# Output tiles issued before the verdict on the segment joints, with the running-sum term split between ScalarE and GpSimd

### What does this kernel compute?

```python
lstm_out = _lstm(x, W_ih, W_hh, b_ih, b_hh)
logits = jnp.einsum('bth,lh->btl', lstm_out, W_lin) + b_lin
g = jnp.argmax(logits, axis=-1)[..., None]
w = g * lstm_out
inc = jnp.cumsum(w, axis=1)
prefix = inc - w
suffix = inc[:, -1:, :] - inc
return 2.0 * lstm_out + prefix * fw_att + suffix * bw_att
...
h = h + _L0_ffn_ref(_layernorm(h, axis=-1), ...)
```

### What was edited?

The output phase moves into the block of the scan phase and runs ahead of the branch; `output_phase` is gone. The branch stands at the end of the three engines; when it is taken, the serial loop runs and the output is computed and stored again. The logits use the gate banks of PSUM. The column of ones that the scan reads lies in PSUM. ScalarE multiplies `inc` by `fw-bw` (`incs`), and GpSimd adds it. VectorE's `w`, `share` and `incs` have three buffers each, and the finished rows overwrite `inc`.

```diff
+            for n in range(N + 1):
+                if n < N:
+                    pool.wait_ge(twice_ready, n + 1)
+                    pool.wait_ge(share_ready, n + 1)
+                    pool.tensor_tensor(sums[:, cols(n)], sums[:, cols(n)], share[n % AHEAD][:], ALU.add)\
+                        .then_inc(weighted, 1)
+                if n >= 1:
+                    m = n - 1
+                    pool.wait_ge(weighted, m + 1)
+                    pool.wait_ge(incs_ready, m + 1)
+                    pool.tensor_tensor(sums[:, cols(m)], sums[:, cols(m)], incs[m % AHEAD][:], ALU.add)\
+                        .then_inc(part_sum, 1)
...
+            act.activation(p_ones[:, 0:1], ones[:, 0:1], ACT.Copy).then_inc(ones_ready, 1)
+            act.wait_ge(h_out[0], STEPS)
+            act.wait_ge(small_ready, 5)
+            for n in range(N + 1):
+                if n < N:
+                    act.activation(sums[:, cols(n)], hid[:, 0, cols(n)], ACT.Copy, scale=2.0).then_inc(twice_ready, 1)
+                    act.wait_ge(w_ready, n + 1)
+                    reach(act, weighted, n - AHEAD + 1)
+                    act.activation(share[n % AHEAD][:], w[n % AHEAD][:], ACT.Copy, scale=nfw[:, 0:1])\
+                        .then_inc(share_ready, 1)
+                if n >= 1:
+                    m = n - 1
+                    act.wait_ge(inc_ready, m + 1)
+                    reach(act, part_sum, m - AHEAD + 1)
+                    act.activation(incs[m % AHEAD][:], inc[:, cols(m)], ACT.Copy, scale=fmb[:, 0:1])\
+                        .then_inc(incs_ready, 1)
+            act.wait_ge(tot_ready, 1)
+            for n in range(N):
+                act.wait_ge(part_sum, n + 1)
+                act.activation(sums[:, cols(n)], sums[:, cols(n)], ACT.Identity, bias=totb[:, 0:1])\
+                    .then_inc(part_ready, 1)
 
             act.wait_ge(broken_ready, 1)
             with act.If(act.value_load(broken[0:1, 0:1], min_val=0, max_val=1) > 0):
...
-            pe.wait_ge(joint_step, 5)
-            pe.matmul(gp[0][0][0][:, 0:1], ones[:], holds[:], start=True, stop=True).then_inc(joint_sum, 1)
...
+            pe.wait_ge(small_ready, 5)
+            for h in range(HALVES):
+                pe.wait_ge(h_out[h], STEPS)
+            for n in range(N):
+                reach(pe, w_ready, n - AHEAD + 1)
+                logits(n).then_inc(logit_psum, 1)
+                if n == 1:
+
+                    pe.wait_ge(joint_step, 5)
+                    pe.matmul(p_part[3][:, 0:1], ones[:], holds[:], start=True, stop=True).then_inc(joint_sum, 1)
+            for n in range(N):
+                pe.wait_ge(part_ready, n + 1)
+                if n == 3:
+                    pe.wait_ge(broken_ready, 1)
+                reach(pe, rows_ready, n - 3)
+                turned(n).then_inc(part_psum, 1)
...
+            def summed(n):
+                start = inc[:, n * OUT - 1:n * OUT] if n else 0.0
+                return dve.tensor_tensor_scan(inc[:, cols(n)], p_ones[:, 0:1].broadcast_to([P, OUT]),
+                                              w[n % AHEAD][:], start, ALU.mult, ALU.add)
...
+            for n in range(N):
+                dve.wait_ge(logit_psum, n + 1)
+
+                reach(dve, share_ready, n - AHEAD + 1)
+                chosen(n).then_inc(w_ready, 1)
+                dve.wait_ge(w_ready, n + 1)
+                reach(dve, inc_ready, n)
+                summed(n).then_inc(inc_ready, 1)
+            dve.wait_ge(inc_ready, N)
+            dve.tensor_scalar(totb[:], inc[:, T - 1:T], bwt[:, 0:1], None, ALU.mult).then_inc(tot_ready, 1)
             dve.wait_ge(joint_sum, 1)
-            dve.tensor_scalar(broken[:], gp[0][0][0][0:1, 0:1], P - 0.5, None, ALU.is_lt).then_inc(broken_ready, 1)
+            dve.tensor_scalar(broken[:], p_part[3][0:1, 0:1], P - 0.5, None, ALU.is_lt).then_inc(broken_ready, 1)
+            dve.wait_ge(tot_ready, 1)
+            for n in range(N):
+                dve.wait_ge(part_psum, n + 1)
+                added(n).then_inc(rows_ready, 1)
 
             dve.wait_ge(broken_ready, 1)
             with dve.If(dve.value_load(broken[0:1, 0:1], min_val=0, max_val=1) > 0):
```

More of the change, by code:

```diff
@@ L842, in _, with scan_phase @@
                     dve.tensor_scalar(wvar[:], wmean[:, :, 1], LN_EPS, None, ALU.add).then_inc(wvar_ready, 1)
-def scan_phase(nc, keep, w_lin, b_lin, fw, bw, T):
-    xr, hid, ones = keep["xr"], keep["hid"], keep["ones"]
+def scan_phase(nc, keep, w_lin, b_lin, fw, bw, out, T):
+    xr, hid, ones, rows, ident = [keep[k] for k in ("xr", "hid", "ones", "rows", "ident")]
     xr_flat = xr.rearrange("p a h l k -> p a h (l k)")
@@ L876, in scan_phase, with cols, done_rows, out_rows @@
         first_sig = sb("first_sig", [P, 1])
+        OUT = 512
+        N = T // OUT
+        TILES = OUT // P
+        AHEAD = 3
+        totb = sb("totb", [P, 1])
+        w = [sb(f"w{i}", [P, OUT]) for i in range(AHEAD)]
+        share = [sb(f"share{i}", [P, OUT]) for i in range(AHEAD)]
+        incs = [sb(f"incs{i}", [P, OUT]) for i in range(AHEAD)]
+        inc = sb("inc", [P, T])
+        sums = sb("sums", [P, T])
+        def cols(n):
+            return slice(n * OUT, (n + 1) * OUT)
+        def done_rows(n):
+            return inc[:, cols(n)].rearrange("p (t d) -> p t d", d=P)
+        def out_rows(n):
+            return out[cols(n), :].rearrange("(t p) d -> p t d", p=P)
+        def res_rows(n):
+            return rows[:, n * TILES:(n + 1) * TILES, 0:P]
         gp = [[[ctx.enter_context(nc.psum_tensor(f"g{s}{h}{q}", [P, 512], F32)) for q in range(2)]
                for h in range(HALVES)] for s in range(2)]
+        p_logit = [gp[0][0][0], gp[0][0][1], gp[0][1][0]]
+        p_ones = gp[0][1][1]
+        p_part = [gp[1][0][0], gp[1][0][1], gp[1][1][0], gp[1][1][1]]
         def gates(s, half, pair):
@@ L923, in scan_phase @@
         solo_h = sem("solo_h")
+        solo_over = sem("solo_over")
+        ones_ready = sem("ones_ready")
+        logit_psum = sem("logit_psum")
+        w_ready = sem("w_ready")
+        inc_ready = sem("inc_ready")
+        tot_ready = sem("tot_ready")
+        twice_ready = sem("twice_ready")
+        share_ready = sem("share_ready")
+        incs_ready = sem("incs_ready")
+        weighted = sem("weighted")
+        part_sum = sem("part_sum")
+        part_ready = sem("part_ready")
+        part_psum = sem("part_psum")
+        rows_ready = sem("rows_ready")
+        stored = sem("stored")
+        again_logit = sem("again_logit")
+        again_w = sem("again_w")
+        again_step = sem("again_step")
+        again_part = sem("again_part")
+        again_psum = sem("again_psum")
+        again_rows = sem("again_rows")
+        again_stored = sem("again_stored")
         PARTS = ((1, 0), (0, 0), (0, 1))
@@ L956, in _ @@
                 sp.dma_start(dst[:], src).then_inc(small_in, 16)
+            for n in range(N):
+                sp.wait_ge(rows_ready, n + 1)
+                sp.dma_start(out_rows(n), done_rows(n)).then_inc(stored, 16)
+            sp.wait_ge(stored, 16 * N)
         @block.scalar
@@ L997, in _ @@
                             tanh_c(h, 1 - par, 1).then_inc(solo_tc, 1)
+                for n in range(N):
+                    act.wait_ge(again_rows, n + 1)
+                    act.dma_start(out_rows(n), done_rows(n)).then_inc(again_stored, 16)
+                act.wait_ge(again_stored, 16 * N)
         @block.tensor
@@ L1072, in _, with logits, turned @@
                 next_group(t)
-            pe.wait_ge(joint_step, 5)
-            pe.matmul(gp[0][0][0][:, 0:1], ones[:], holds[:], start=True, stop=True).then_inc(joint_sum, 1)
+            def logits(n):
+                for kc in range(HALVES):
+                    mm = pe.matmul(p_logit[n % AHEAD][:], wdiff[:, kc, :], hid[:, kc, cols(n)], start=(kc == 0),
+                                   stop=(kc == HALVES - 1))
+                return mm
+            def turned(n):
+                for t in range(TILES):
+                    mm = pe.transpose(p_part[n % 4][:, t * P:(t + 1) * P],
+                                      sums[:, n * OUT + t * P:n * OUT + (t + 1) * P], ident[:])
+                return mm
+            pe.wait_ge(small_ready, 5)
[13 more added lines that the diff above has]
+                turned(n).then_inc(part_psum, 1)
             pe.wait_ge(broken_ready, 1)
@@ L1096, in _ @@
                         last.then_inc(solo_gates, 1)
+                pe.wait_ge(solo_over, 1)
+                for n in range(N):
+                    reach(pe, again_w, n - AHEAD + 1)
+                    logits(n).then_inc(again_logit, 1)
+                pe.wait_ge(again_part, N)
+                for n in range(N):
+                    reach(pe, again_rows, n - 3)
+                    turned(n).then_inc(again_psum, 1)
         @block.vector
@@ L1158, in _, with chosen, added @@
             dve.tensor_reduce(holds[:], joint[:].rearrange(flat), AX.X, ALU.min).then_inc(joint_step, 1)
```

(50 more changed lines are left out.)

### What did one profiled run look like?

How to read it: one execution, slowest core, us unless ns; L and a number is a source line. 1 busy time by engine, 2 the same in 40 slices (tenths; PEclk the granted TensorE clock), 3 DMA queues, 4 the chain that set the end, 5 groups by cost and what they waited for, 6 DMA issues and landing times. The chain is left out here.

```text
span 698.6 us, 24803 instructions; the slowest of 8 cores (693.4 to 698.6 us)
## 1 busy us (share of the span) xinstructions
PE 618.6 (89%) x10364; PEld 564.1 (81%) x10364; DVE 497.0 (71%) x1587; ACT 358.3 (51%) x1197; POOL 268.7 (38%) x428
## 2 busy tenths in 40 slices
PE   0869999998789949999999999999999999997643
PEld 0758888887677739999999999999999999997213
DVE  3767888887447966676767676777777777777395
ACT  4466887884527963444444444444444444444233
POOL 2476878876815522222222222222222222222270
PEclk9998999999799969999999999999999999999786
DMA  8501111100000000000000000000000000000005
GB/s 184 164 17 31 32 31 32 31 16 2 1 1 0 2 1 2 4 3 3 4 4 3 3 3 3 4 3 3 3 3 3 4 4 3 3 3 2 3 0 136
DMA packets 12114, 13.18 MB, mean 19 GB/s; under 512 B 1624, under 2 KB 11230, under 8 KB 11744
## 3 DMA queue, kind: packets, MB, share of 16 engines
q1 hardware_dynamic: 12000, 11.56, 6.2%
HBM read 9.20 MB, written 2.36 MB: 17 GB/s over the span
## 5 line engine op out<-in xcount | busy, mean ns | idle before, releaser
L1039 PE MATMUL g<-hop,whh 128*128 128x72 f16 x5712 | 206.8, 198 | 1.8 <-DVE hop L1113 1.4
L1012 PE MATMUL g<-xr_words,wih 128*128 128x144 f16 x2880 | 204.9, 228 | 3.2 <-PEq L75 3.2
L1039 PEld LDWEIGHTS g<-hop,whh 128*128 128x128 f16 x5712 | 191.7, 100 | 14.2 <-DVE hop L1113 1.9
L1012 PEld LDWEIGHTS g<-xr_words,wih 128*128 128x128 f16 x2880 | 186.0, 99 | 3.6 <-issue 3.6
L964 ACT ACTIVATE gi<-g 128x144 f32<-128x144 f32 x240 | 70.3, 293 | 144.9 <-PE g L1039 143.8
L1108 DVE TENSOR_TENSOR_SCAN cpair<-fo,cpair 128x144 f32<-128x144 f32 x240 | 109.9, 458 | 10.6 <-ACT fo L967 2.3
L1103 DVE SCALAR_TENSOR_TENSOR cpair<-gi 128x72 f32<-128x72 f32 x240 | 53.3, 222 | 85.9 <-ACT gi L964 85.9
L894 POOL TENSOR_TENSOR hid<-fo,tc 128x72 f32<-128x72 f32 x128 | 49.7, 389 | 153.8 <-ACT tc L972 153.8
L972 ACT ACTIVATE tc<-cpair 128x72 f32<-128x72 f32 x240 | 64.3, 268 | 69.3 <-DVE cpair L1108 69.3
L894 POOL TENSOR_TENSOR warm_h<-fo,tc 128x72 f32<-128x72 f32 x112 | 42.8, 382 | 134.1 <-ACT tc L972 134.1
L1113 DVE SCALAR_TENSOR_TENSOR hop<-fo,tc 128x72 f16<-128x72 f32 x240 | 64.7, 270 | 13.1
(11 more groups left out here) (157 smaller groups left out, 760.5 us busy)
## 6 DMA issues: line engine op xcount, KB each, us to landing
xc<-x SPq DMA_DIRECT2D x16, 256.0 KB, 2.7
out<-done_rows SPq DMA_DIRECT2D x9, 256.0 KB, 4.0
xr_words<-w_hh SPq DMA_DIRECT2D x1, 1024.0 KB
xr_words<-w_ih SPq DMA_DIRECT2D x1, 1024.0 KB
wun_both<-w_spline SPq DMA_DIRECT2D x1, 768.0 KB
rows<-txt SPq DMA_DIRECT2D x2, 256.0 KB, 3.7
ekT_both<-w_ih SPq DMA_DIRECT2D x1, 512.0 KB
squares<-w_qkv SPq DMA_DIRECT2D x1, 384.0 KB, 6.1
```

The source lines that it names most:

```text
L1012: mm = pe.matmul(out, wih[:, wp, kc, m, :], xr[:, xp, kc, l0:l0 + GROUP, k0:k0 + S], start=(g == 0 and kc == 0 and (wp, xp) == PARTS[0]), ...
L1039: return pe.matmul(gates(s, half, m // 2)[:, m % 2, k, :], whh[:, part[0], kc, half * 4 + m, :], hop[:, par, part[1], kc, :], start=False, ...
```

### What were the times without the change?

| what | value |
|---|---|
| time, median of 3 | 700.32 us (699.77 to 700.49) |
| the profiled execution's own time | 700.53 us |
| its span | 698.6 us |
| busy: TensorE, VectorE, ScalarE, GpSimd | 618.6, 497.0, 358.3, 268.7 us |
| 648 to 653 us: busy TensorE, VectorE, ScalarE, GpSimd | 0.27, 0.15, 0, 0 us |
| 653 to 661 us: the same, and granted clock | 7.72, 2.59, 2.93, 1.53 us; 0.71 |
| 661 to 684 us: the same, and granted clock | 10.13, 21.93, 8.59, 16.16 us; 0.80 |
| 684 to 699 us: the same, and granted clock | 5.99, 6.15, 5.39, 0 us; 0.73 |
| 684 to 699 us: DMA share, rate | 0.61, 158 GB/s |

### What was expected?

GpSimd's additions were taken to bound the output stream. First store at 671.4 us plus 12.2 to the end gave a span of 683.6; 1.9 between span and time made 685.5, and 1 for the branch 686.5 us, range 682.5 to 692.

### Did it help?

Faster: a run takes 2.3% less time than it did.

The changed kernel takes 683.99 us against 700.32 us before: 16.3 us less, a ratio of 0.9767 with a 95% interval of 0.9744 to 0.9789.

The account below looks back on a forecast made before the run.

Parts of the forecast that it names:

- The start of the output: After the joint test's reduction: VectorE starts its output right behind it, near 647.65 us, 9.4 us sooner than before.
- VectorE's tile: In the output stream: VectorE's work falls to 0.75 + 1.27 us and gaps, about 2.15 us a tile.
- GpSimd bounds the stream: In the output stream: two GpSimd additions a tile, 1.28 plus 0.08 us each; 17 from 651.4 end near 674.5 us.
- PSUM ones free GpSimd: GpSimd's additions beside the scan take 1.28 us, not 2.16; if not, one 0.87 us stall per tile, time near 693.
- From the first store to the end: At the kernel's end: 12.2 us from first store issue, as before; from 671.4 this gives a span of 683.6 us.
- One us for the branch's code among the stores: At the kernel's end: the branch behind the rows hides mostly under the stores; 1 us added for code fetches.

### Why was the prediction right?

The kernel got 16.3 us faster because three things took place together, and each is measured. Beside each kernel, the kernel before was timed again on the same chip. Moving the output ahead of the verdict and the branch (with the one block and the three buffers that came with it) gave 6.0 us (693.2 against 699.3). With the scan's column of ones also read from PSUM it was 12.7 us (687.0 against 699.7), so that operand gave 6.7; put back to SBUF alone in the changed kernel it cost some 7 (689.9 against 699.3). With the scaling and adding of the running sum also handed to ScalarE and GpSimd it was 16.3 us (684.0 against 700.3), so this gave the last 3.6. The time from the last hidden values to the end, averaged over the cores, fell step by step from 53.0 to 46.4, 40.4 and 36.3 us. A single time is sure to a microsecond or two, so the steps are sizes and not exact shares.

- **The start of the output, forecast 9.4 us sooner.** It was 9.65 sooner: 647.42 against 657.07. The waits of the kernel before between the end of the joint test and VectorE's first output were 0.8 us for the verdict, 3.95 for the branch, at most 0.9 for the block boundary, and 3.8 for the first logit matmuls, at a granted clock of 0.50. The branch is the difference to the same kernel without it, which took 3.8 us less. This step holds.
- **VectorE's tile, forecast 2.15 us.** It took 1.96. I left a gap behind the scan, and the next mask-and-multiply starts 0.08 us before the scan's end.
- **GpSimd bounds the stream, at 1.28 plus 0.08 us an addition.** It is the slower of the two, but additions follow each other every 1.23 us, as one starts before the last has ended, and the last one ended at 671.93, not 674.5. This is the mis-sized term. It set the first store only through ScalarE, whose last scaled sum waited 0.71 us for a buffer; ScalarE began to add the total at 666.49, where I had 669.3. From there to the first store it took 2.7 us where I had 2.1, so the store went at 669.19, not 671.4.
- **PSUM ones free GpSimd.** This holds: additions beside a scan took 1.27 us, and 2.19 with the ones back in SBUF. For that case I had put the time near 693 us, 6.5 above the forecast. It took 689.9, which is 5.9 us above the changed kernel (some 7 when each is set against its own kernel before): the size was about right, and the base was 2.5 us too high.
- **From the first store to the end, 12.2 us.** It was 12.0.
- **One us for the branch's code among the stores.** The traces do not show it. TensorE's jump took 5.2 us but ended 1.5 us before the last store had landed, and with all branches left out the time from the first store to the end was 11.4 us in place of 11.6. The time of that kernel was another 1.3 us lower, within the noise, so that a cost of this size is not excluded.

In the profiled execution (683.1 us) the forecast was 3.4 us too high: 2.2 from the first store, 1.0 from the branch and 0.2 from the stores. The median execution was 0.9 us slower than this one, which brought it nearer to the forecast by chance.

What I had misjudged, and the time did not show, is how the parts add. I took the earlier start as a gain of its own. With it alone, only 6.0 us came through; beside the PSUM ones and the handed-over sum it was worth 9.7 (the kernel with those two alone took 6.6 us less than before). Alone, it let the scan and GpSimd's addition meet in the other order every second tile: the scan took 2.35 us in place of 1.27, and VectorE's tile went from 2.81 to 3.2 us. A contention that had stretched only GpSimd's additions, which had time to spare, fell on the bottleneck. It was the PSUM operand that removed it: with it VectorE's three operations took 2.50 us a tile.

The Trainium skill, page "SBUF — State Buffer", section "SBUF: two separate sides", states that a VectorE operation with two SBUF inputs and a GpSimd operation that reads SBUF exclude each other, and that whichever starts first keeps the shared ports while the other is blocked. The traces agree: scan 1.27 and addition 2.02 us when the scan was first, 2.35 and 1.26 us when both started at 653.38, and no stretch at all once one scan input lay in PSUM. In the rows the blocked one ends about 1.07 us after the other.

### What carries over to other kernels?

Where VectorE and GpSimd work side by side, look for VectorE operations with two SBUF inputs, a broadcast constant included, and try that constant in PSUM: here one operand was worth 6.7 us. Before moving work earlier, ask in which order two contending instructions will then meet, as the loss can pass from an idle engine to the one that bounds. A branch that everybody waits for is worth timing on each engine: here it took 3.53 us on TensorE, whose skipped body is the longest, and under 0.1 us on the others. Under the last stores it cost little or nothing.

### What was not expected of the hardware?

The granted clock at the start of the logits is not the same on all cores. In the changed kernel TensorE had been idle for 2.07 us on both of the cores below. The stretches are 643 to 645, 645 to 647 and 647 to 649 us, first core 5 and then core 3. Behind each length stand the busy us of TensorE's matmuls, its weight loads, VectorE, ScalarE and GpSimd with their counts, then the granted clock, the DMA share and GB/s:

```profile
643.00:645.00 2.00, 0.23 (x7) 0.10 (x4) 1.79 (x7) 1.41 (x8) 0.62 (x2) 1.00 0.00 0
645.00:647.00 2.00, 1.70 (x4) 0.87 (x5) 1.91 (x8) 0.29 (x1) 0.15 (x1) 1.00 0.03 8
647.00:649.00 2.00, 2.00 (x8) 0.95 (x6) 1.93 (x4) 0.80 (x2) 0.00 (x0) 1.00 0.01 4
...
643.00:645.00 2.00, 0.96 (x3) 0.51 (x4) 1.84 (x10) 0.88 (x3) 0.65 (x2) 1.00 0.00 0
645.00:647.00 2.00, 2.00 (x4) 0.78 (x3) 1.62 (x4) 0.00 (x0) 0.00 (x0) 0.61 0.04 8
647.00:649.00 2.00, 2.00 (x4) 0.91 (x3) 1.52 (x2) 1.24 (x2) 0.80 (x1) 0.53 0.01 4
```

Core 5 kept 1.00 (2.4 GHz), and its first eight logit matmuls took 3.67 us. Core 3 fell to near half (1.2 GHz) after its matmuls had begun again at 644.04, and they took 5.37 us. Its first store came 25.8 us after the start of the last hidden values' write, against 24.4 us on core 5 and on the six others. So 1.4 us of a core's way to its first store depend on whether and when the clock falls. That can move the time of the slowest core: here core 3 was not the slowest, but in the profiled execution with the ones in SBUF the slowest core was one whose clock fell.
